# A four-unit attention and expert kernel on eight cores: every transfer from one queue, and the down weights issued later

## The chip, the cores and the metric

One Trainium2 chip, 8 cores. Every core runs the same program on its own eighth of the batch (8 of 64 sequences of 64 rows), with no exchange between cores. The metric is the device time of the slowest core in microseconds, the median of several runs. Engines are named TensorE (PE), VectorE (DVE), ScalarE (ACT), GpSimd (POOL) and SyncE (SP, which here only issues transfers).

## The reference, cut to what matters

```python
x = x + xattn_1(layernorm(x), ctx, ctx, gamma)      # 8 heads of 8 rows, softmax over 256 columns
x = x + ffn_1(layernorm(x), gate_w, bias, ...)      # router, top 4 of 16 experts, and one shared expert
x = x + xattn_2(layernorm(x), ctx, ctx, Wq, Wk, Wv, Wo)
x = x + ffn_2(layernorm(x), w1, w2, w3)             # rmsnorm, 8-bit activations, ternary weights
```

where the part that the change touches is

```python
qk = einsum('bhdq,bhdl->bhql', qh, kh) / sqrt(8)            # per head: 8 rows of q and of k
ret = einsum('bhql,bhdl->bhdq', softmax(qk), vh)
expert = silu(y @ wg.T) * (y @ wu.T) @ wd.T                 # 17 of them; wd are the down weights
```

## The kernel before

A core's 8 sequences are 4 **units** (u = 0 to 3) of two sequences, 128 rows of 256 values each. Every unit passes four stages: head attention with the context, experts, second attention, last feed-forward block.

The order of all work is written out by hand. `ORDER` (L49 to L96) holds one list for each engine; an entry such as `1A2` is unit 1, stage letter A, step 2, and `run` (L430) calls the engine's handler for each in turn. An engine does its list strictly in order, so a wait in one step holds whatever is behind it on that engine. The letters that matter here:

- `L` on SP, `load_weights` (L471): L0 to L8 are the nine groups of gate and up weights (256 KB, then 512 KB each) into four staging buffers; from L4 on, a group waits until GpSimd is done with the buffer's last user (L474). L9 is all down weights `wd` in one transfer of 2176 KB (L478). L10 is w1 and w2 (1408 KB) and waits for GpSimd's last group (L480), L11 is w3.
- `U` on ACT and POOL, `split_weights` (L599, L566): ScalarE rounds a group to the high part `wgu_h` (L605), then GpSimd subtracts it from the staged group to get the low part `wgu_l` (L569).
- `A`, attention inputs: on ACT step 2 rounds the context to its high part and step 3 the normalised rows (L617, L620); on DVE steps 2 and 3 subtract to get the low parts (L846), step 1 normalises (L840). For units 1 to 3 these parts are sent to DRAM by `send_rows` (L437), four transfers to each unit (L442, L446), because they have to change partitions.
- `P`: `fetch_rows` (L449) waits until the four have landed, and from unit 2 on also until the transposed scores of unit u - 2 are done (L455), and fetches them into `aug` with four transfers of 192 KB (L457).
- `EARLY = 1` (L467) says who issues these for which unit. For unit 1 it is ScalarE's queue: `early_rows` (L622) in the steps 1P0 and 1P1 (sends) and 1P2 (fetch). For units 2 and 3 it is SP's: the sends in steps A2 and A3 (L507) and the fetch in P0 (L511).
- `H`, head scores: TensorE computes q·k (L1184), VectorE takes their maxima (L862) and, behind the last of a unit, makes the high and low part of the maxima (L873, L874). `M` turns them (L1194 or L1197 on TensorE, L881 or L883 on VectorE). `X` is the transposed scores on TensorE (L1214, L1222) and the exponentials on ScalarE (L645), `V` the values (L1238), `K` the padded context (L636 on ScalarE).
- `I2` on DVE is a set of constants: memsets, the cast of the identity (L804) and copies of it (L806). It stands between the last `H` and `M` of unit 0.
- `Q0` on ACT sums the absolute values of w1 and w2 (L696, L698) as soon as L10 has landed; `E` and `T` are the experts' steps, whose first one for unit 0 stands right behind Q0.
- `W` on TensorE are matmuls of ones that keep it busy (L1136).

Around the place of the change, before it:

```
SP:   ... 0L3 2N1 0L9 0L4 3N0 0L6 0L5 0L7 0L8 2A2 2A3 0I0 3N1 2P0 0L10 0L11 1M0 ...
ACT:  ... 1A2 0U0 0U1 1A3 0U2 1P0 0C2 1P1 0U3 1C2 2A2 1K0 1P2 0U4 0X0 0X1 2A3 ...
POOL: ... 2A0 0U0 0U1 0U2 0U3 0U4 0U5 ...
DVE:  ... 0H6 0H7 0I2 2A2 0M0 2A1 3A0 2A3 1H0 ...
PE:   ... 0H6 1K0 0W2 0W3 0W4 0W5 0M0 0W6 0X0 ... 0V2 1H0 0V3 1H2 ... 0E0 0E1 1X0 ...
```

Of the kernel before, what the change touches and what calls it, by code (L numbers as in the profile page):

```python
# [9 lines left out]
ACT = mybir.ActivationFunctionType  # L10
AX = mybir.AxisListType  # L11

P = 128
# [19 lines left out]
class Chain:  # L33
# [14 lines left out]
RING = True  # L48
ORDER = {  # L49
    "SP": """  # L50
    0N0 0N1 1N1 2N0 0L2 1N0 0L0 0L1 0I1 0L3 2N1 0L9 0L4 3N0 0L6 0L5 0L7 0L8 2A2 2A3 0I0 3N1 2P0 0L10 0L11 1M0
    3A2 2M0 3A3 1G0 3P0 2G0 3M0 3G0 0D25 1D25 2D25 3D25
    """,
    "POOL": """
    0I0 0A0 0I1 0I2 1A0 0I3 2A0 0U0 0U1 0U2 0U3 0U4 0U5 0U6 0U7 0U8 3A0 0R0 0C0 1R0 2R0 0D2 1C0 0D17 3R0 2C0 1D2
    2D2 1D17 3C0 2D17 3D2 3D17
    """,
    "ACT": """
    0A2 0A3 0K0 0O0 1A2 0U0 0U1 1A3 0U2 1P0 0C2 1P1 0U3 1C2 2A2 1K0 1P2 0U4 0X0 0X1 2A3 0X2 0X3 0U5 0X4 0X5 0X6
    0U6 0X7 0U7 0G0 0U8 3A2 2K0 0R2 0R3 0Q0 0E0 0Q1 0E1 1X0 1X1 0T0 0T1 1X2 1X3 0E2 1X4 1X5 0E3 0T2 0Q3 0T3 0E4  # L60
    0T4 3A3 0E5 0E6 1X6 0T5 1X7 2X0 1G0 2X1 0T6 0E7 2X2 0E8 2X3 0T7 0T8 2X4 2X5 2X6 2X7 0C3 1R2 1R3 2G0 0C5 1E0
    0Q4 1E1 0C6 1T0 0Q5 1E2 1T1 2C2 1T2 1E3 1T3 1E4 3K0 1E5 1T4 1E6 2R2 1T5 1E7 1T6 2R3 1T7 1E8 0D11 0D12 2E0
    0D14 1T8 2E1 2T0 3X0 3X1 2T1 2E2 3X2 3X3 2T2 2E3 3X4 3X5 2E4 2T3 3X6 3X7 3G0 1C3 2T4 2E5 0D16 2E6 0D28 1C5
    2T5 1C6 3C2 2T6 2E7 2E8 3R2 2T7 3R3 2T8 3E0 3E1 3T0 3T1 3E2 3E3 3T2 3T3 0D24 3E4 3E5 2C3 3T4 3E6 2C5 3T5 2C6
    1D11 3E7 3T6 3E8 1D12 1D14 3T7 1D16 3T8 1D28 2D11 2D12 3C3 2D14 2D16 2D28 3C5 3C6 1D24 2D24 3D11 3D12 3D14
    3D16 3D28 3D24
    """,
    "DVE": """
    0A0 0I1 0A1 0A2 0I0 0A3 0I4 0O1 1A0 1A2 0I3 0I5 1A1 0H0 1A3 0H1 2A0 0H2 0H3 0H4 0H5 0H6 0H7 0I2 2A2 0M0 2A1
# [59 lines left out]
def program(nc, x, ctx, gamma, gate_w, bias, w_gu, w_d, w_proj, w12, w3, out):  # L129
# [25 lines left out]
    with ExitStack() as stack:  # L155
# [124 lines left out]
        def group(n):  # L280
            return slice(group_at[n], group_at[n + 1])
# [148 lines left out]
        def run(eng, handlers):  # L430
            for u, stage, *k in steps[eng]:
                if stage in handlers:
                    handlers[stage](u, *k)
# [3 lines left out]
        def send_rows(eng, u, side):  # L437

            first, second = PARTS[side][0]
            ready = (xh_ready, ch_ready)[side]  # L440
            eng.wait_ge(ready.sem, ready.at(u))
            eng.dma_start(rows[u - 1, :, :, first:second + 1:second - first, side, :].rearrange("h r c l -> (h r) c l"),  # L442
                          xs[:, side, 0, :].bitcast(F32).unsqueeze(1).to_broadcast([P, 2, L]))\
               .then_inc(rows_out[side].sem, 16)
            eng.wait_ge(low_ready[side].sem, low_ready[side].at(u))
            eng.dma_start(rows[u - 1, :, :, PARTS[side][1][0], side, :].rearrange("h r l -> (h r) l"),  # L446
                          xs[:, side, 1, :].bitcast(F32)).then_inc(rows_out[side].sem, 16)

        def fetch_rows(eng, u):  # L449
            for side in range(2):  # L450
                eng.wait_ge(rows_out[side].sem, rows_out[side].at(u - 1, 1))
            if u == 1:
                eng.wait_ge(pool_constants.sem, ROWS_READY)
            else:
                eng.wait_ge(s2_ready.sem, s2_ready.at(u - 2, 7))  # L455
            for g in range(4):
                eng.dma_start(aug[u % 2][32 * g:32 * g + 24, :, :, :].rearrange("r s a l -> r s (a l)").bitcast(F32),  # L457
                              rows[u - 1, 4 * g:4 * g + 4, :, :, :, :].rearrange("s r c a l -> (r c) s (a l)"))\
                   .then_inc(aug_in[u % 2].sem, 16)

        def send_maxima(eng, u):
            eng.wait_ge(mt_copied.sem, mt_copied.at(u))
            for i in range(2):
                eng.dma_start(qaug[u % 2][24 + i:P:32, :, :].bitcast(F32), mT[16 * i:16 * i + 16, :])\
                   .then_inc(max_in.sem, 16)

        EARLY = 1  # L467

        @block.sync
        def _(sp):  # L470
            def load_weights(_, k):  # L471
                if k < NG:
                    if k >= 4:
                        sp.wait_ge(split_l.sem, k - 3)  # L474
                    n = group_at[k + 1] - group_at[k]
                    sp.dma_start(stage_at[k % 4][:, 0:n], w_gu[:, group(k)]).then_inc(gu_in[k].sem, 16)
                elif k == NG:
                    sp.dma_start(wd[:, :, :], w_d).then_inc(wd_in.sem, 16)  # L478
                elif k == NG + 1:
                    sp.wait_ge(split_l.sem, NG)  # L480
                    sp.dma_start(stage[:, 0:4 * HID], w12).then_inc(w12_in.sem, 16)
                else:
                    sp.wait_ge(tail_zeroed.sem, 1)
                    sp.dma_start(w3s[:, 0:(HK - 1) * L].rearrange("p (c n) -> p c n", n=L),
                                 w3[0:(HK - 1) * P, :].rearrange("(c p) n -> p c n", p=P)).then_inc(w3_in.sem, 16)
                    sp.dma_start(w3s[0:HR, (HK - 1) * L:HK * L], w3[(HK - 1) * P:HID, :]).then_inc(w3_in.sem, 16)

            def constants(_, k):
                if k == 0:
                    sp.dma_start(gamma_b[:, :], gamma.partition_broadcast(P)).then_inc(const_in.sem, 16)  # L490
                    sp.dma_start(gw[:, :, :], gate_w).then_inc(const_in.sem, 16)
                    sp.dma_start(bias_b[:, :], bias.partition_broadcast(P)).then_inc(const_in.sem, 16)
                if k == 1:
                    sp.wait_ge(pool_constants.sem, PROJ_ZEROED)
                    for b in range(2):
                        r = slice(D * b, D * b + D)
                        sp.dma_start(proj[r, 0:3, r], w_proj[:, 0:3, :]).then_inc(proj_in.sem, 16)
                        sp.dma_start(proj[r, 3 + b, :].rearrange("p (a n) -> p a n", a=2), w_proj[:, 3:5, :])\
                          .then_inc(proj_in.sem, 16)

            def inputs(u, k):
                if k == 0:
                    sp.dma_start(xr[u][:, :], x_u[u]).then_inc(x_in[u].sem, 16)
                else:
                    sp.dma_start(cx[u][:, :], c_u[u]).then_inc(c_in[u].sem, 16)

            def attention_inputs(u, k):  # L507
                if u > EARLY and k in (2, 3):
                    send_rows(sp, u, 3 - k)

            def operands(u, _):  # L511
                if u > EARLY:
                    fetch_rows(sp, u)

            def maxima(u, _):
                send_maxima(sp, u)

            def quotient_rows(u, _):
                sp.wait_ge(od_copied.sem, od_copied.at(u))
                sp.wait_ge(x1_ready.sem, x1_ready.at(u - 1))  # L520
                for g in range(4):
                    for half in range(2):
                        at = 32 * g + 16 * half
                        sp.dma_start(taken[at:at + 16, :, :], od_sb[32 * g:32 * g + 32, half * L:(half + 1) * L])\  # L524
                          .then_inc(taken_in.sem, 16)

            def last_block(u, k):
                if k == 25:
                    sp.wait_ge(xo_ready.sem, xo_ready.at(u))
                    sp.dma_start(o_u[u], xr[u][:, :]).then_inc(out_sent.sem, 16)  # L530

            run("SP", {"L": load_weights, "I": constants, "N": inputs, "A": attention_inputs, "P": operands,
                       "M": maxima, "G": quotient_rows, "D": last_block})
            sp.wait_ge(out_sent.sem, out_sent.at(NU - 1))
# [55 lines left out]
        def _(act):  # L590
# [16 lines left out]
            def attention_inputs(u, k):  # L607
# [10 lines left out]
                else:  # L618
                    act.wait_ge(xn_ready.sem, xn_ready.at(u))
                    act.copy(xs[:, 0, 0, :], xn[:, :]).then_inc(xh_ready.sem, 1)  # L620

            def early_rows(u, k):  # L622
                if k < 2:
                    send_rows(act, u, 1 - k)
                else:
                    fetch_rows(act, u)

            def values_in(u, k):
                src = score_buffer(u, "K", k)[:, 0, :]
# [107 lines left out]
            def last_block(u, k):  # L737
# [18 lines left out]
                if k == 24:  # L756
                    for i, (a, b) in enumerate(((0, HA), (HA, HK - 1))):
                        src = score_buffer(u, "D", 24)[:, i, 0:HA * P // 2].bitcast(BF16)
                        act.wait_ge(hbt_ready.sem, hbt_ready.at(u, i))
                        if i == 1:  # L760
                            act.copy(hbT[p][0:HR, b, :], src[0:HR, (b - a) * P:(b - a + 1) * P])
                        act.copy(hbT[p][:, a:b, :].rearrange("p a b -> p (a b)"), src[:, 0:(b - a) * P])\
                           .then_inc(hbt_copied.sem, 1)

            run("ACT", {"O": operand_rows, "U": split_weights, "A": attention_inputs, "P": early_rows, "K": values_in,
                        "X": exponentials, "G": quotient_rows, "R": router, "E": expert, "T": turned,
                        "Q": weights_quantised, "C": second, "D": last_block})

# [706 lines left out]
```

## Time and profile before

| what | us |
|---|---|
| median of 3 runs (lowest, highest) | 226.16 (225.56, 226.2) |
| the profiled execution | 224.6 |
| its span, slowest core (0) | 222.6 |
| spans of the eight cores | 219.6 to 222.6 |
| TensorE busy, core 0 | 193.4 (87%) |
| VectorE busy | 164.4 (74%) |
| ScalarE busy | 111.4 (50%) |
| GpSimd busy | 38.4 (17%) |

A span is the time from the first to the last instruction of a core; what lies around it is in the device time only. Starts are counted from the span's start on that core. A group of instructions in the trace has its start, its busy time, the engine, the line, what it writes and reads, how often, and in brackets the idle time before it with what ended it. An engine name with a q (SPq, ACTq) is the engine's queue issuing a transfer.

### The profile page before, as it was taken

Reading aid. Unit: us, or ns where it says so; the run is one execution under the profiler, and the core shown is the slowest. Engines: PE = TensorE matmul, PEld = TensorE weight load, DVE = VectorE, ACT = ScalarE, POOL = GpSimd, SP = SyncE. Lnnn points to the kernel's source line nnn. Section 1 sums busy time; section 2 is a strip of 40 time slices with the busy share of each in tenths; the row PEclk is TensorE's granted clock in tenths of the full one; section 3 lists DMA queues with packets and bytes.
Section 4 is the critical chain, followed back from the end, with each engine's and each line's share of the span. In section 5 each row is a group of like instructions: output and inputs, shape, how many; then the busy total and the mean of one; then the engine's idle time right before and its main releaser. Section 6 shows DMA issues by size and latency. Waiting matters only on the chain.

```text
span 222.6 us, 3967 instructions; the slowest of 8 cores (219.6 to 222.6 us)
## 1 busy us (share of the span) xinstructions
PE 193.4 (87%) x1384; PEld 138.6 (62%) x1384; DVE 164.4 (74%) x450; ACT 111.4 (50%) x232; POOL 38.4 (17%) x43
## 2 busy tenths in 40 slices
PE   1768699966899999979989999999999999977784
PEld 0645574454657765646767777666867777854562
DVE  4896940299884996487899996624788779999873
ACT  3556458731778138666652345845542433533341
POOL 7428744580000000020000100000000010110100
PEclk9965555699679999999999999999999999999999
DMA  6999999568500002250100000001000000000001
GB/s 116 253 286 324 271 245 201 162 141 264 178 27 0 0 0 82 58 133 8 42 0 1 0 9 0 1 3 30 18 3 0 1 0 4 0 0 24 0 27 47
DMA packets 10139, 16.46 MB, mean 74 GB/s; under 512 B 2024, under 2 KB 7560, under 8 KB 9864
## 3 DMA queue, kind: packets, MB, share of 16 engines
q1 hardware_dynamic: 8856, 14.64, 23.8%
q10 hardware_dynamic: 1264, 1.57, 3.1%
q8 instruction: 11, 0.18, 0.4%
q14 instruction: 8, 0.07, 0.1%
HBM read 12.44 MB, written 2.88 MB: 69 GB/s over the span
## 4 chain that ended last, share of the span: by engine, by line
PE 50%; DVE 27%; issue 5%; DMA 5%; SPq 5%; ACT 5%; POOL 1%; ACTq 0%; DVEq 0%
PE GU L1287 15%; DVE mneg L862 9%; PE Y L1307 8%; PE OD L1238 6%; SPq L524 4%; DVE taken L894 3%; PE S L1214 3%; PE GU L1295 2%; DMA proj<-in_w_proj 2%; PE GU L1319 2%; DVE work L955 2%; DMA taken<-od_sb 2%; PE OD L1136 2%; PE S L1391 2%; ACT kmask L725 1%
## 5 line engine op out<-in xcount | busy, mean ns | idle before, releaser
L1287 PE MATMUL GU<-wgu_h,yT_split 128*128 128x512 f32 (+1 forms) x144 | 53.2, 418 | 0.3
L1307 PE MATMUL Y<-wd,work 128*128 128x256 f32 x136 | 35.1, 385 | 0.1
L862 DVE TENSOR_REDUCE mneg<-S 128x4 f32<-128x1024 f32 x27 | 32.1, 1219 | 2.4 <-PE S L1184 2.3
L1287 PEld LDWEIGHTS GU<-wgu_h,yT_split 128*128 128x128 f32 x144 | 27.6, 196 | 9.7 <-issue 2.4
L645 ACT ACTIVATE E<-S 128x1024 f32<-128x1024 f32 x30 | 29.7, 1026 | 7.5 <-PE S L1214 5.3
L1287 PE MATMUL GU<-wgu_l,yT_split 128*128 128x512 f32 (+1 forms) x72 | 28.3, 393 | 0.0
L1307 PEld LDWEIGHTS Y<-wd,work 128*128 128x128 f32 x136 | 23.9, 191 | 4.1 <-issue 0.8
L682 ACT ACTIVATE work<-GU 128x256 f32<-128x256 f32 (+1 forms) x36 | 13.4, 373 | 24.2 <-PE GU L1287 24.2
L939 DVE SCALAR_TENSOR_TENSOR work<-work,GU 128x256 f32<-128x256 f32 (+1 forms) x36 | 14.5, 402 | 12.6 <-ACT work L682 12.5
L691 ACT COPY work<-GU 128x256 f32<-128x256 f32 (+1 forms) x36 | 12.9, 362 | 21.1 <-PE GU L1295 20.7
L569 POOL TENSOR_TENSOR wgu_l<-late,wgu_h 128x1024 fp32r<-128x1024 f32 (+1 forms) x9 | 19.9, 2238 | 10.4 <-ACT wgu_h L605 10.4
L955 DVE SCALAR_TENSOR_TENSOR work<-work,cw,GU 128x128 f32<-128x128 f32 x64 | 19.3, 344 | 0.9
L1238 PE MATMUL OD<-E,vpad 128*32 128x256 f32 x256 | 19.6, 434 | 0.0
L560 POOL TENSOR_TENSOR c_rstd<-c_ve,mhalf 128x1 f32<-128x1 f32 x4 | 2.2, 547 | 78.1 <-DVE c_ve L830 78.1
L1287 PEld LDWEIGHTS GU<-wgu_l,yT_split 128*128 128x128 f32 x72 | 14.2, 198 | 1.7
L1295 PE MATMUL GU<-ident,work 128*128 128x128 f32 x68 | 14.0, 286 | 0.3 <-DVE work L955 0.2
L862 DVE TENSOR_REDUCE mneg<-GU 128x4 f32<-128x1024 f32 x5 | 6.1, 1219 | 10.0 <-PE S L1184 9.9
L1184 PE MATMUL S<-aug 24*128 24x256 f32 x108 | 9.6, 376 | 3.8 <-DVE mneg L862 2.2
L1295 PEld LDWEIGHTS GU<-ident,work 128*128 128x128 f32 x68 | 8.6, 142 | 5.0 <-DVE work L955 1.3
L1238 PEld LDWEIGHTS OD<-E,vpad 128*32 128x32 f32 x256 | 7.3, 119 | 6.7 <-issue 3.3
L1136 PE MATMUL Y<-ones 128*128 128x128 f32 x48 | 10.7, 366 | 0.8 <-DVE ones L780 0.8
L1214 PE MATMUL S<-aug 26*128 26x256 f32 (+1 forms) x120 | 10.4, 372 | 0.7 <-DVE yT_split L881 0.5
(206 smaller groups left out, 327.3 us busy)
## 6 DMA issues: line engine op xcount, KB each, us to landing
late<-in_w_gu SPq DMA_DIRECT2D x8, 512.0 KB, 7.1
wd<-in_w_d SPq DMA_DIRECT2D x1, 2176.0 KB, 12.6
aug<-rows SPq DMA_DIRECT2D x8, 192.0 KB
late<-in_w SPq DMA_DIRECT2D x1, 1408.0 KB, 7.9
rows<-xs SPq DMA_DIRECT2D x4, 256.0 KB, 5.2
aug<-rows ACTq DMA_DIRECT2D x4, 192.0 KB
taken<-od_sb SPq DMA_DIRECT2D x24, 32.0 KB, 1.9
late<-in_w SPq DMA_DIRECT2D x1, 640.0 KB, 7.5
```

Source lines behind the costliest of these rows:

```text
L569: pool.tensor_tensor(wgu_l[:, group(k)], stage_at[k % 4][:, 0:n], wgu_h[:, group(k)].bitcast(F32), ALU.subtract).then_inc(split_l.sem, 1)
L645: act.activation(E[m % 2][:, g0:g0 + 2, :, :].rearrange("p a b c -> p a (b c)"), score_buffer(u, "X", k)[:, :, :], ACT.Exp, scale=float(DH ...
L682: act.activation(th[m % 2][:, 0:gates], GU[m % 2][:, 0:gates], ACT.Tanh, scale=0.5)\
L862: dve.tensor_reduce(dst, score_buffer(u, "H", k)[:, :, :].rearrange("p v (c l) -> p v c l", c=2), AX.X, ALU.max, negate=True).then_inc(s1_ ...
L939: dve.scalar_tensor_tensor(g1[m % 2][:, 0:gates], th[m % 2][:, 0:gates], 1.0, GU[m % 2][:, 0:gates], ALU.add, ALU.mult).then_inc(g1_ready. ...
L955: ins = dve.scalar_tensor_tensor(h[m % 2][:, i * P:(i + 1) * P], g1[m % 2][:, i * P:(i + 1) * P], cw[u % 2][:, e:e + 1], GU[m % 2][:, (2 + ...
L1136: pe.matmul(idle, ones[:, :], ones[:, :], start=True, stop=True)
L1214: ins = pe.matmul(dst[i][:, v, c * L:(c + 1) * L], kaug[u % 2][r, s, c * P:(c + 1) * P], qaug[u % 2][r, s, :], start=True, stop=(u > 0))
L1238: ins = pe.matmul(OD[32 * g:32 * g + 32, half], vpad[u % 2][:, c, at:at + 32], E[m % 2][:, g, c, :], start=(s == 0 and c == 0), stop=(s % ...
L1287: ins = pe.matmul(GU[m % 2][:, 0:width], b[:, c, :], a[:, at:at + width], start=(i == 0), stop=(i == len(parts) - 1))
L1295: ins = pe.transpose(GU[m % 2][:, i * P:(i + 1) * P], h[m % 2][:, i * P:(i + 1) * P], ident[:, :])
L1307: ins = pe.matmul(Y[:, 0:L], hT[m % 3][:, i * P:(i + 1) * P], wd[:, e, :], start=(e == 0), stop=(e == NX - 1))
```

## The change

The sends of unit 1's rows go from ScalarE's queue to SyncE's, in the place where the down weights were issued; unit 1's fetch goes to SyncE's queue behind weight group 4; the down weights are issued behind unit 2's fetch. The lists of DVE, PE and POOL are the same.

```diff
 "SP":
-    0N0 0N1 1N1 2N0 0L2 1N0 0L0 0L1 0I1 0L3 2N1 0L9 0L4 3N0 0L6 0L5 0L7 0L8 2A2 2A3 0I0 3N1 2P0 0L10 0L11 1M0
-    3A2 2M0 3A3 1G0 3P0 2G0 3M0 3G0 0D25 1D25 2D25 3D25
+    0N0 0N1 1N1 2N0 0L2 1N0 0L0 0L1 0I1 0L3 2N1 1A2 1A3 0L4 3N0 1P0 0L6 0L5 0L7 0L8 2A2 2A3 0I0 3N1 2P0 0L9 0L10 0L11
+    1M0 3A2 2M0 3A3 1G0 3P0 2G0 3M0 3G0 0D25 1D25 2D25 3D25
 "ACT":
-    0A2 0A3 0K0 0O0 1A2 0U0 0U1 1A3 0U2 1P0 0C2 1P1 0U3 1C2 2A2 1K0 1P2 0U4 0X0 0X1 2A3 ...
+    0A2 0A3 0K0 0O0 1A2 0U0 0U1 1A3 0U2 0C2 0U3 1C2 2A2 1K0 0U4 0X0 0X1 2A3 ...
...
-        EARLY = 1
-
...
             def attention_inputs(u, k):
-                if u > EARLY and k in (2, 3):
+                if u > 0 and k in (2, 3):
                     send_rows(sp, u, 3 - k)

             def operands(u, _):
-                if u > EARLY:
-                    fetch_rows(sp, u)
+                fetch_rows(sp, u)
...
-            def early_rows(u, k):
-                if k < 2:
-                    send_rows(act, u, 1 - k)
-                else:
-                    fetch_rows(act, u)
-
...
-            run("ACT", {"O": operand_rows, "U": split_weights, "A": attention_inputs, "P": early_rows, "K": values_in,
+            run("ACT", {"O": operand_rows, "U": split_weights, "A": attention_inputs, "K": values_in,
```

## Rows read from the trace of the kernel before

**Rows 1.** Spans and mean granted TensorE clock of the cores
```profile
core 0: 222.6 us, clock 0.916
...
core 2: 219.9 us, clock 0.944
```
**Rows 2.** Timeline of ScalarE: unit 1's first exponentials, core 0, then core 2
```profile
63.13 1.94 ACT L645 ACTIVATE E<-S 128x1024 f32<-128x1024 f32 x2 [0.35 <-PE S L1214]
...
60.33 1.93 ACT L645 ACTIVATE E<-S 128x1024 f32<-128x1024 f32 x2
```
**Rows 3.** The page's 40 slices of 5.6 us, in tenths: clock and DMA, core 0
```profile
PEclk9965555699679999999999999999999999999999
DMA  6999999568500002250100000001000000000001
```
**Rows 4.** Chain of waits, core 0: start us, us, what
```profile
28.44 0.43 DVE yT_split L881
...
42.97 4.47 DVE mneg L862 x4
```
**Rows 5.** Timeline of ScalarE and its queue, core 0: start us, us, what
```profile
25.32 0.44 ACT L636 COPY vpad<-S 128x128 f32<-128x128 f32 x2 [0.55 <-PE S L1168]
26.36 2.09 ACTq L457 DMA_DIRECT2D aug<-rows  x4
28.49 1.05 ACT L605 CAST wgu_h<-late 128x1024 fp32r<-128x1024 f32 x1 [2.73 <-issue]
```
**Rows 6.** Timeline of SyncE's queue, core 0
```profile
9.94 0.44 SPq L478 DMA_DIRECT2D wd<-in_w_d  x1
19.57 0.33 SPq L476 DMA_DIRECT2D late<-in_w_gu  x1
...
24.18 8.15 SPq L476 DMA_DIRECT2D late<-in_w_gu  x4
...
43.23 1.57 SPq L457 DMA_DIRECT2D aug<-rows  x4
```
**Rows 7.** DMA issues, core 0: count, KB each, median us from issue to landing
```profile
late<-in_w_gu SPq DMA_DIRECT2D x8, 512.0 KB, 7.1
wd<-in_w_d SPq DMA_DIRECT2D x1, 2176.0 KB, 12.6
```
**Rows 8.** Timeline of GpSimd, core 0: groups 0 to 3, then group 4
```profile
18.27 8.20 POOL L569 TENSOR_TENSOR wgu_l<-late,wgu_h 128x512 fp32r<-128x512 f32 x4
29.62 2.36 POOL L569 TENSOR_TENSOR wgu_l<-late,wgu_h 128x1024 fp32r<-128x1024 f32 x1 [3.15 <-ACT wgu_h L605]
```
**Rows 9.** Timeline of VectorE, core 0
```profile
26.98 0.18 DVE L873 CAST work<-mneg 128x32 fp32r<-128x32 f32 x1
27.20 0.19 DVE L874 TENSOR_TENSOR work<-mneg,work 128x32 fp32r<-128x32 f32 x1
...
27.76 0.23 DVE L804 CAST ident_bf<-ident 128x128 bf16<-128x128 f32 x1
```
**Rows 10.** Timelines: VectorE and GpSimd of core 6, then of core 5
```profile
25.65 1.18 DVE L873 CAST work<-mneg 128x32 fp32r<-128x32 f32 x1
...
18.60 8.19 POOL L569 TENSOR_TENSOR wgu_l<-late,wgu_h 128x512 fp32r<-128x512 f32 x4
...
28.69 2.39 DVE L840 TENSOR_SCALAR xn<-xr,a_mv,a_rstd 128x256 f32<-128x256 f32 x1
...
28.58 2.35 POOL L569 TENSOR_TENSOR wgu_l<-late,wgu_h 128x1024 fp32r<-128x1024 f32 x1 [1.54 <-ACT wgu_h L605]
```
**Rows 11.** Busy time in stretches of 5 us, core 0: engines, clock, DMA share, GB/s
```profile
10.00:15.00 5.00, 2.32 (x13) 1.85 (x13) 4.59 (x14) 2.75 (x6) 1.65 (x2) 0.74 1.02 288
50.00:55.00 5.00, 3.23 (x32) 2.40 (x32) 4.79 (x9) 0.35 (x1) 0.55 (x1) 1.00 0.78 250
```
**Rows 12.** Timeline of TensorE, core 0: last scores of unit 0 on S
```profile
39.12 0.42 PE L1222 MATMUL S<-yT_split 8*128 8x256 f32 x4
```
**Rows 13.** Timeline of ScalarE, core 2
```profile
55.70 1.38 ACT L696 ACTIVATE w1q<-late 128x1408 bf16<-128x1408 f32 x1 [1.78 <-DMA late<-in_w]
```

More of the change, by code:

```diff
@@ L58 @@
     "ACT": """
[L59 to L66, printed above, removed]
+    0A2 0A3 0K0 0O0 1A2 0U0 0U1 1A3 0U2 0C2 0U3 1C2 2A2 1K0 0U4 0X0 0X1 2A3 0X2 0X3 0U5 0X4 0X5 0X6 0U6 0X7 0U7 0G0
+    0U8 3A2 2K0 0R2 0R3 0Q0 0E0 0Q1 0E1 1X0 1X1 0T0 0T1 1X2 1X3 0E2 1X4 1X5 0E3 0T2 0Q3 0T3 0E4 0T4 3A3 0E5 0E6 1X6
+    0T5 1X7 2X0 1G0 2X1 0T6 0E7 2X2 0E8 2X3 0T7 0T8 2X4 2X5 2X6 2X7 0C3 1R2 1R3 2G0 0C5 1E0 0Q4 1E1 0C6 1T0 0Q5 1E2
+    1T1 2C2 1T2 1E3 1T3 1E4 3K0 1E5 1T4 1E6 2R2 1T5 1E7 1T6 2R3 1T7 1E8 0D11 0D12 2E0 0D14 1T8 2E1 2T0 3X0 3X1 2T1 2E2
+    3X2 3X3 2T2 2E3 3X4 3X5 2E4 2T3 3X6 3X7 3G0 1C3 2T4 2E5 0D16 2E6 0D28 1C5 2T5 1C6 3C2 2T6 2E7 2E8 3R2 2T7 3R3 2T8
+    3E0 3E1 3T0 3T1 3E2 3E3 3T2 3T3 0D24 3E4 3E5 2C3 3T4 3E6 2C5 3T5 2C6 1D11 3E7 3T6 3E8 1D12 1D14 3T7 1D16 3T8 1D28
+    2D11 2D12 3C3 2D14 2D16 2D28 3C5 3C6 1D24 2D24 3D11 3D12 3D14 3D16 3D28 3D24
     """,
```

## The prediction

> **What bounds the kernel now.** I read the cores first. The slowest, core 0, takes 222.6 us and core 2 takes 219.9 [rows 1]. Then the start of unit 1's exponentials: 63.13 us on core 0 and 60.33 on core 2 [rows 2]. That gap is 2.80 us and the gap of the spans is 2.7, so everything behind that point takes the same time on both (about 159.5 us), and the time of the kernel is set by when the slowest core gets there. The change lies wholly ahead of it, so only the first 63 us have to be worked out.
>
> In those, the DMA row of the 40 slices is full (9) from slice 2 to slice 7 and the clock row is at half from the third slice to the seventh [rows 3]. A full DMA row invites the thought that transfers bound this stretch. The chain of waits says otherwise: on core 0 it goes through VectorE's CAST of unit 0's maxima (L881, 28.44), then TensorE and ScalarE, then VectorE's reductions of unit 1 from 42.97 [rows 4]. No transfer stands in it between 13 us and the end of the unit-1 reductions. Unit 1's own head scores begin when TensorE reaches them in its written order, behind unit 0's values, and TensorE's order isn't changed. So unit 1's operands in place sooner buy nothing by themselves.
>
> **Part 1: unit 1's rows leave ScalarE's queue.** Four sends (0.4 to 0.6 us of issue each) and four fetches (2.09 us together) go, with their waits. The fetch is what matters: ScalarE finished its vpad copies at 25.76, its queue then waited and issued until 28.45, and only then came the split of weight group 4, at 28.49 [rows 5]. Group 4 was issued at 19.57 [rows 6] and such a load takes a median of 7.1 us to land, with a backlog ahead of it [rows 7]. Without the 2176 KB of the down weights in front it should land by about 25 us (bounds 23 to 26.7). Then ScalarE does group 4 from 25.8 to 26.8 instead of 28.5 to 29.5. ScalarE's next work, the first exponentials, waits for TensorE until 30.4, so ScalarE's own gain is hidden: nothing.
>
> GpSimd is what the freed ScalarE triggers. It subtracts group 3 until 26.47 and then idles until 29.62, where group 4 comes (2.36 us) [rows 8]. After the change group 4 follows at about 26.9 (26.8 plus the 0.08 us lag seen at 29.54 to 29.62) and runs until 29.2. In exactly that stretch VectorE has the short operations that lead to the second scores: the cast L873 at 26.98, the subtraction L874 at 27.20, the cast L804 at 27.76, then L806, L846 and L881 [rows 4, 9].
>
> What happens when they overlap is shown by rows of other cores. On core 6 the same L873 started at 25.65 and took 1.18 us instead of 0.18; it ended at 26.83, just as GpSimd's group 3 ended at 26.79. On core 5 the TENSOR_SCALAR L840 started at 28.69, behind a subtraction that GpSimd ran from 28.58 to 30.93, and took 2.39 us, ending 0.15 behind it [rows 10]; the same operation lasts 0.40 on core 0. So a VectorE cast or scaling from SBUF to SBUF waits for the whole GpSimd instruction. In the kernel before, ScalarE's fetch kept group 4 out of the way of the casts by accident, and the operation caught on core 5 had slack until 32.6.
>
> Price on core 0: L873 would start at 26.98, GpSimd's group 4 holds until 29.24, so **2.25 us**. Lower bound: L873 and L874 slip in first and the cast L804 is the first one caught. It ends at 29.4 instead of 27.9: 1.5 us. L873 would have to beat GpSimd by 0.1 us for that, so I take the upper value. Upper bound: a whole instruction and its tail, 2.36 + 0.15 = 2.5. Below nothing: no row speaks for a gain, since the chain has no other entry here. If group 4 landed later than 28.3 the price would be nothing.
>
> The Trainium skill (SBUF — State Buffer, Who interferes with whom) states that VectorE's copy, cast and tensor_scalar in their two-port mode and GpSimd exclude each other for the whole instruction, whoever starts first. Rows 10 agree, with 1.18 against 0.18 us. It adds that an operation with two SBUF inputs contends with a GpSimd instruction that reads SBUF. By that, L874 and L846 are caught too, and even where L873 wins the race the price would be 2.2 us rather than 1.5; no row here shows it.
>
> Behind 28.4 us nothing soaks this up: TensorE waits for L881, and the chain then runs TensorE, ScalarE, VectorE back to back until 57 us.
>
> **Part 2: the eight transfers on SyncE's queue.** The sends of unit 1 wait for copies that end at 10.5 to 15.8 us. Queued behind them is group 4's load, which waits for GpSimd until 19.57 anyway. The fetch would go out at about 20.4 and take 2 us; behind it is group 6, issued at 24.18 before, when GpSimd is done with a buffer [rows 6]. The rows have then to be landed by 22.2. Left on the queues at 10 us are about 1 MB plus these 0.77 MB, some 6 us at the 288 GB/s of that stretch [rows 11], so they land at 18 to 20. Cost nothing; each further microsecond past 22.2 would push group 6, which ScalarE uses only at 40.5.
>
> **Part 3: the down weights behind unit 2's fetch.** Issued at 9.94 before, now behind unit 2's fetch. That fetch went out at 43.23 [rows 6], held by its rows' landing; now the last scores of unit 0 hold it, which end at 39.5 [rows 12], or 41.7 with part 1. The first use of the down weights is at 70.3 us, and they land at about 55: nothing lost there. Late next are the loads behind them: w1/w2 for ScalarE's absolute sums. The queue holds 768 + 2176 + 1408 KB, 4.46 MB. At the 288 GB/s of the weight stage that is 15.5 us [rows 11]; with 2 us to the first byte w1/w2 land at 59.2. If the fetch takes 4.3 us, as it did before (45.0 to 49.3), and the rest runs at the 250 GB/s of the second of rows 11, they land at 41.7 + 2 + 4.3 + 8.9 + 5.8 = 62.7. With the slow fetch and 288 GB/s it is 60.7, which I take. On core 2 ScalarE waited 1.78 us for this load and began at 55.70; its exponentials came 4.6 us later [rows 2, 13]. So the new limit is 65.3 (63.8 to 67.3). Part 1 alone puts core 0 at 63.13 + 2.25 = 65.4. The two limits lie beside each other, so part 3 adds nothing on the slowest core; the others are pulled up towards it, which doesn't count. If the cover of part 1 is gone, part 3 is worth what (b) says.
>
> **Sum.** 2.25 + 0 + 0 us. The profiled execution took 224.6 us, span 222.6 and 2.0 around it; by this it would take 226.85. The median of the runs is 226.16, 1.6 above the profiled one, so I forecast 226.16 + 2.25 = **228.4 us**, +1.0%.
>
> **The rivals.**
> (a) The GpSimd collision, as above: 228.4, with 227.7 if only L804 is caught. Chance 0.56.
> (b) Not slower: the collision does not happen, since group 4 lands or is granted late, or VectorE's short operations get through between GpSimd's instructions. For it: on cores 2 to 6 L873 came while GpSimd was busy and was merely late by up to 1 us. Against it: there GpSimd had no next instruction waiting. It decides if GpSimd's group 4 starts behind 28.4 us. Then everything in part 3 is 2.2 us sooner: w1/w2 land at 58.5 (57.0 to 60.5), their limit is 63.1 (61.6 to 65.1) against core 0's 63.13, and the time is 226.0 to 227, likeliest 226.2. Chance 0.22: 0.12 within 0.3%, 0.05 to either side.
> (c) The loads decide: w1/w2 land clearly later than 60.8, where they overtake part 1. At 61.9, half way from my value up to the bound, the exponentials start at 66.5, 3.4 us above before: 229.5; at the bound 230.3. For it: the down weights took 12.6 us to land before [rows 7], 8 us of them by their size at 288 GB/s. Against it: then some 1 MB stood ahead of them, as well as ScalarE's rows beside them. Chance 0.12.
> (d) The clock. Cores 0 and 2 run the same program, 2.80 us apart, with mean clocks of 0.916 and 0.944 [rows 1, 2]. A shifted start can fall either way: 225.3 if the slowest core gets full speed sooner, 231 if it loses more. Chance 0.10, half to either side.
>
> **Numbers.** A run of three spreads by 0.3% (225.56 to 226.2), about what can be told from no change. Slower by more: (a) less 0.02, (c), 0.05 of (b) and half of (d), 0.76. Within: 0.14. Faster: 0.10. The range goes from the bottom of (b), 226.1, to 230.1, above (c).
>
> **What would show it.** Right: ScalarE's group 4 at about 25.8, GpSimd without a gap between groups 3 and 4, L873 or L874 or L804 lasting 1.5 to 2.3 us, L881 at 29.9 to 30.8, and all cores' exponentials of unit 1 later by 2 or more. The wait for w1/w2 should appear on ScalarE on most cores. Wrong: L881 still at 28.4, or a GpSimd gap behind group 3; then part 1 fails. Wrong too if unit 1's exponentials shift less than L881 does: then slack that I don't see took it up.

## The result, and the profile after

The changed kernel takes 228.52 us (median of 4 runs, 228.1 to 229.42) beside 225.99 for the kernel before, timed beside it (4 runs, 225.56 to 226.2): ratio 1.012 [1.0083, 1.0157]. The brackets behind a ratio are its 95% interval. Timed again later (e9 below) it is 228.53 beside 226.02, ratio 1.0109 [1.0093, 1.0124]. In some executions the cores of one die run longer or the whole is over 1.5% above the fastest of its kernel; the ratios leave these out. The profiled execution took 228.22 us, with a span of 226.2. Functions stand about ten lines higher in the changed file, so L863, L864, L794 and L871 below are L873, L874, L804 and L881 of before.

Spans and mean granted clock of some cores, after:
```profile
core 0: 226.0 us, clock 0.893
core 1: 226.2 us, clock 0.893
```
The slowest is now core 1, with core 0 just behind it; core 0 was at 222.6 [rows 1].

**The collision.** Timelines of core 1, GpSimd and then VectorE:
```profile
18.93 10.51 POOL L565 TENSOR_TENSOR wgu_l<-late,wgu_h 128x512 fp32r<-128x512 f32 x5
...
27.14 2.33 DVE L863 CAST work<-mneg 128x32 fp32r<-128x32 f32 x1
...
30.75 0.41 DVE L871 CAST yT_split<-GU 128x256 fp32r<-128x256 f32 x1
```
GpSimd's five subtractions are one group without a gap (18.93 to 29.44), where before four were followed by 3.15 us of idling [rows 8]. The cast of the maxima starts under the fifth and ends at 29.47, 0.03 us behind it: 2.33 us for what takes 0.18 [rows 9]. On core 2, where GpSimd's group of five ends at 29.64, it is the operation behind that cast:
```profile
27.41 2.27 DVE L864 TENSOR_TENSOR work<-mneg,work 128x32 fp32r<-128x32 f32 x1
```
And on core 0 a third, GpSimd and VectorE:
```profile
27.52 2.35 POOL L565 TENSOR_TENSOR wgu_l<-late,wgu_h 128x1024 fp32r<-128x1024 f32 x1 [0.37 <-ACT wgu_h L601]
...
27.95 2.00 DVE L794 CAST ident_bf<-ident 128x128 bf16<-128x128 f32 x1
```
On every one of the eight cores exactly one operation lasts 2.00 to 2.37 us: the cast of the maxima on two, the subtraction on four, the cast of the identity on two. Whichever it is, the copy of the turned maxima (L871) starts at 30.50 in the mean of the cores, 28.23 before: 2.27 later. The chain of waits of core 1 has it as a step:
```profile
27.14 2.35 DVE work L863
...
30.75 0.42 DVE yT_split L871
```

**The queue.** Timeline of SyncE's queue, core 0:
```profile
21.19 1.57 SPq L456 DMA_DIRECT2D aug<-rows  x4
24.87 5.35 SPq L473 DMA_DIRECT2D late<-in_w_gu  x4
...
41.64 1.57 SPq L456 DMA_DIRECT2D aug<-rows  x4
43.25 0.36 SPq L475 DMA_DIRECT2D wd<-in_w_d  x1
50.74 0.36 SPq L478 DMA_DIRECT2D late<-in_w  x1
```
Unit 1's rows are fetched at 21.19 instead of 26.36 [rows 5], group 6 goes out at 24.87 instead of 24.18 [rows 6], and the down weights at 43.25. The last line is w1/w2. It doesn't follow the down weights at once: on all cores SyncE's queue waits 6.8 to 7.1 us there for GpSimd's last group. Before, the same load went out at 48.65 on core 0, also when GpSimd let it go. The page gives what each load takes to land, on core 1:
```profile
wd<-in_w_d SPq DMA_DIRECT2D x1, 2176.0 KB, 12.5
rows<-xs SPq DMA_DIRECT2D x6, 256.0 KB, 2.9
late<-in_w SPq DMA_DIRECT2D x1, 1408.0 KB, 9.0
```

**Who gets to the exponentials of unit 1 late.** ScalarE waits for w1/w2 on five cores, by 1.62 to 2.80 us; here core 3, then core 1, which does not wait:
```profile
58.56 1.38 ACT L686 ACTIVATE w1q<-late 128x1408 bf16<-128x1408 f32 x1 [2.57 <-DMA late<-in_w]
...
60.25 1.37 ACT L686 ACTIVATE w1q<-late 128x1408 bf16<-128x1408 f32 x1
...
66.27 1.02 ACT L635 ACTIVATE E<-S 128x1024 f32<-128x1024 f32 x1
```
The exponentials come at 66.27 on core 1 and 66.03 on core 0, which had 63.13 [rows 2]. The span less that start is 159.9 and 160.0, and was 159.5: on these cores next to nothing changed behind this point. The three cores that wait for no load are the latest ones (66.02 to 66.27), and they have one thing more in common. TensorE's turning of unit 0's quotients, core 1 and core 2:
```profile
48.29 3.37 PE L1240 MATMUL S<-od_sb,take 128*128 128x256 f32 x8
...
47.67 1.99 PE L1240 MATMUL S<-od_sb,take 128*128 128x256 f32 x8
```
The same eight multiplications last 3.37 us at the 1.2 GHz level and 1.99 at 2.4. Busy time in stretches (columns: PE, PEld, DVE, ACT, POOL, granted clock, DMA share, GB/s), core 1 of after:
```profile
43.00:48.00 5.00, 5.00 (x49) 2.24 (x42) 2.55 (x3) 3.60 (x5) 4.08 (x2) 0.50 0.97 182
48.00:53.00 5.00, 4.32 (x16) 3.48 (x15) 3.40 (x3) 1.38 (x4) 3.47 (x3) 0.67 0.98 322
```
The granted clock is 0.50 up to 48 us and averages 0.67 behind it, so the engine is at the lower level until about 51. The slowest core of before shows 0.99 in the stretch from 43 to 48. In this step alone the lower level costs 1.4 us. The chains of waits of core 0, after and then before, show what each part makes late there:
```profile
42.23 1.87 PE OD L1228 x16
...
51.52 1.77 DVE taken L884
```
```profile
40.27 1.86 PE OD L1238 x16
...
47.51 1.76 DVE taken L894
```
Unit 0's last values come 1.96 us later, which is the collision. VectorE's use of the turned quotients comes 4.01 later; the other 2.05 are added while TensorE is at the lower level. By the exponentials 2.90 are left (66.03 against 63.13), so 1.1 us are taken up again on the way.

### The profile page after: what moved, and what is told of

It reads as the page before. It is cut to its first block, busy times and chain, and to the rows that moved or that the text cites. A ratio compares the mean times of both kernels' runs of the same rounds, so it can differ in the third digit from the quotient of the medians.

```text
span 226.2 us, 3967 instructions; the slowest of 8 cores (222.2 to 226.2 us)
## 1 busy us (share of the span) xinstructions
PE 196.4 (87%) x1384; PEld 141.6 (63%) x1384; DVE 166.7 (74%) x450; ACT 111.4 (49%) x232; POOL 38.4 (17%) x43
## 4 chain that ended last, share of the span: by engine, by line
PE 60%; DVE 24%; ACT 5%; issue 4%; DMA 2%; SPq 2%; POOL 1%; DVEq 0%; ACTq 0%
PE GU L1277 16%; PE Y L1297 9%; PE OD L1228 7%; DVE mneg L852 7%; PE GU L1285 3%; PE S L1204 3%; DVE taken L884 2%; PE OD L1126 2%; PE Y L1126 2%; SPq L520 2%; DVE work L945 2%; ACT kmask L715 2%; PE S L1381 1%; PE S L1240 1%; PE S L1327 1%
## 5 line engine op out<-in xcount | busy, mean ns | idle before, releaser
L1277 PE MATMUL GU<-wgu_l,yT_split 128*128 128x512 f32 (+1 forms) x72 | 28.1, 390 | 0.0
L1228 PE MATMUL OD<-E,vpad 128*32 128x256 f32 x256 | 20.4, 447 | 0.0
L1285 PE MATMUL GU<-ident,work 128*128 128x128 f32 x68 | 13.8, 282 | 1.1 <-DVE work L938 0.9
L1174 PE MATMUL S<-aug 24*128 24x256 f32 x108 | 10.2, 389 | 4.6 <-DVE mneg L852 3.0
L1126 PE MATMUL Y<-ones 128*128 128x128 f32 x48 | 12.1, 408 | 1.2 <-DVE ones L770 1.2
L1174 PEld LDWEIGHTS S<-aug 24*128 24x128 f32 x108 | 6.3, 228 | 9.1 <-issue 4.2
L1126 PEld LDWEIGHTS Y<-ones 128*128 128x128 f32 x48 | 10.2, 298 | 2.7 <-DVE ones L770 1.6
```

The lines of the kernel that those rows point to most:

```text
L1126: pe.matmul(idle, ones[:, :], ones[:, :], start=True, stop=True)
L1174: ins = pe.matmul(dst[i][:, v, c * L:(c + 1) * L], qaug[u % 2][r, s, c * P:(c + 1) * P], kaug[u % 2][r, s, :], start=True, stop=True)
L1228: ins = pe.matmul(OD[32 * g:32 * g + 32, half], vpad[u % 2][:, c, at:at + 32], E[m % 2][:, g, c, :], start=(s == 0 and c == 0), stop=(s % ...
L1277: ins = pe.matmul(GU[m % 2][:, 0:width], b[:, c, :], a[:, at:at + width], start=(i == 0), stop=(i == len(parts) - 1))
L1285: ins = pe.transpose(GU[m % 2][:, i * P:(i + 1) * P], h[m % 2][:, i * P:(i + 1) * P], ident[:, :])
```

## The experiments

Two theories stood against each other: all of the loss is the collision (and part 3 is free), or late loads have a price of their own. A third, that the clock alone moved the time, stands in some of the expectations.

**e1, the collision taken out.** GpSimd waits with group 4 until VectorE has copied the turned maxima; all else is as changed.
```
+                if k == 4:
+                    pool.wait_ge(mt_copied.sem, mt_copied.at(0))
```


> The changed kernel with one more wait: GpSimd starts its subtraction of weight group 4 only when VectorE has copied unit 0's turned maxima. Collision theory: on all eight cores no VectorE operation between 26.5 and 29 us lasts over 0.5 us, the copy of the maxima is back at 28.0 to 28.6 us (29.8 to 30.8 in the changed kernel), and the time is 226.0 to 227.2, that is 1.3 to 2.5 below the changed kernel. Loads theory (the late down weights and the w1/w2 load behind them decide): the copy is back at 28.4 but the exponentials of unit 1 stay where they were in the changed kernel, and the time is 228 or more. Clock theory: no fixed relation; the time stays within 0.5 of the changed kernel.

Measured: 227.74 us, ratio 1.0095 [1.0059, 1.0131]. The collision is gone: GpSimd's group 4 follows L873, this file's copy of the maxima, and that copy is back at 28.1 to 29.1. But now ScalarE waits for w1/w2 on all eight cores, by 1.8 to 7.4 us. GpSimd, ScalarE and SyncE's queue on core 6:
```profile
29.31 2.40 POOL L567 TENSOR_TENSOR wgu_l<-late,wgu_h 128x1024 fp32r<-128x1024 f32 x1 [2.03 <-DVE yT_split L873]
...
61.42 1.38 ACT L688 ACTIVATE w1q<-late 128x1408 bf16<-128x1408 f32 x1 [7.38 <-DMA late<-in_w]
...
43.38 0.36 SPq L475 DMA_DIRECT2D wd<-in_w_d  x1
47.63 0.36 SPq L478 DMA_DIRECT2D late<-in_w  x1
```
w1/w2 go out at 47.3 to 49.3 us over the cores, sooner than in the changed kernel (50.74 and 51.08 on its cores 0 and 1), since GpSimd is done sooner, and land no sooner: at 58.2 to 61.4 against 57.7 to 61.2, on this core 13.8 us after their issue. On five cores TensorE waits as well, 1.6 to 2.7 us for the copies of unit 1's maxima. And the delay does not end at the exponentials. On the six cores where ScalarE waited over 4 us, the span less their start is 160.9 to 162.3; on the other two it is 159.1 and 159.0, as before. Stretches on core 6, then core 0 of before (columns as above):
```profile
63.00:66.00 3.00, 0.20 (x4) 0.19 (x2) 1.13 (x6) 3.00 (x6) 0.00 (x0) 0.50 0.02 5
66.00:69.00 3.00, 3.00 (x21) 2.18 (x24) 2.19 (x7) 2.50 (x6) 0.00 (x0) 0.50 0.00 0
```
```profile
66.00:69.00 3.00, 3.00 (x28) 1.82 (x21) 1.40 (x3) 2.28 (x4) 0.00 (x0) 1.00 0.02 5
```
TensorE stood nearly idle for 3 us and then ran on at the lower level; the six cores all show 0.50 from 66 to 69, the other two 1.00. The profiled execution was the slowest of the six (229.8), so its trace overstates the price. The time fell between the two ranges that were expected, 226.0 to 227.2 and 228 or more. Taking the collision away brought back less than 1 us; a second limit lay right under it.

**e2, the collision alone.** The kernel before with ScalarE's group 4 ahead of its fetch of unit 1's rows.
```
-    ... 1K0 1P2 0U4 0X0 ...
+    ... 1K0 0U4 1P2 0X0 ...
```


> The kernel before, with one swap on ScalarE alone: the split of weight group 4 goes ahead of the fetch of unit 1's rows. No transfer changes its queue, and the down weights stay early. Collision theory: if group 4 has landed by about 27 us, GpSimd's group 4 starts by 27.5 and one VectorE operation on each core lasts 1.3 to 2.4 us, the copy of unit 0's maxima comes 1.3 to 2.3 us later, and the time is 227.3 to 228.5. If group 4 lands only behind 28.3 us, nothing is caught and the time is 226. Loads theory and queue theory: nothing that they name has changed, so 226.0 within 0.5.

Measured: 227.81 us, ratio 1.007 [1.0047, 1.0093], 1.6 us by the ratio (1.1 to 2.1). All eight cores have a held operation, of 1.92 to 2.57 us with what is grouped with it, and the down weights go out early, all from the queues of before. Core 0:
```profile
26.73 2.31 DVE L873 CAST work<-mneg 128x32 fp32r<-128x32 f32 x1
```
So the collision by itself costs about 1.6 us, and needs neither the move to SyncE's queue nor the late down weights.

**e3, the late down weights alone.** The kernel before with `0L9` behind `2P0`; ScalarE keeps unit 1's rows.
```
-    0N0 ... 2N1 0L9 0L4 ... 2P0 0L10 0L11
+    0N0 ... 2N1 0L4 ... 2P0 0L9 0L10 0L11
```


> The kernel before, with the down weights alone issued behind unit 2's fetch; unit 1's rows stay on ScalarE's queue. Collision theory: ScalarE still waits for and issues the fetch first, though the rows land sooner; its 2.1 us of issue keep group 4's subtraction behind 28 us, so at most the last short operations are caught, and the time is 226.0 to 227.0. w1/w2 land at 57 to 60 us and ScalarE waits for them for 1 to 4 us on most cores. Loads theory: the wait for w1/w2 sets the slowest core as well, and the time is 227.5 or more.

Measured: 230.38 us, ratio 1.0199 [1.017, 1.0227]. This is far above the 226.0 to 227.0 of the collision theory and within the "227.5 or more" of the loads theory: with nothing ahead of L881 held by group 4 on any core it is slower than the whole change. ScalarE waits 2.2 to 7.3 us for w1/w2, and on four cores TensorE waits for the copies of unit 1's maxima as well. Core 3, SyncE's queue, ScalarE, TensorE:
```profile
44.59 0.42 SPq L478 DMA_DIRECT2D wd<-in_w_d  x1
47.59 0.36 SPq L481 DMA_DIRECT2D late<-in_w  x1
...
61.90 1.38 ACT L696 ACTIVATE w1q<-late 128x1408 bf16<-128x1408 f32 x1 [7.33 <-DMA late<-in_w]
...
64.29 0.80 PE L1214 MATMUL S<-aug 26*128 26x256 f32 x8 [4.30 <-DMA aug<-mT]
```
The load was issued at 47.59 and took 14.3 us. Unit 2's fetch goes out at 39.7 to 43.0 us over these cores and at 39.4 to 40.7 in e1, which may be why this is the dearer of the two; no run tests it.

**e4 and e10, the rows on SyncE's queue alone.** The change with the down weights put back to where they were.
```
-    ... 0L3 2N1 1A2 1A3 0L4 ... 2P0 0L9 0L10
+    ... 0L3 2N1 0L9 1A2 1A3 0L4 ... 2P0 0L10
```


> The changed kernel with the down weights back in their early place, so that only the rows' sends and the fetch of unit 1 have moved to SyncE's queue, behind the down weights. Collision theory: it depends on when group 4 lands behind the 2176 KB: where GpSimd's group 4 starts between 26.4 and 28.3 us the VectorE operation that follows is caught until it ends; I expect starts of 27 to 28.5 and the time at 227.0 to 228.5. Loads theory: w1/w2 land as in the kernel before, so 226.0 within 0.5. Queue theory (the sends on SyncE hold up the weight groups): SyncE's queue waits for the rows to land behind the down weights, until 24 to 26 us, and groups 5 to 8 come later, with no effect before 35 us.

> The kernel of e4 again (the change without its late down weights: they go out at about 9.4 us), on the same chip as e9. 228.1, ratio 1.009, from e4; the collision on seven or eight cores.

Measured: 228.13 us, ratio 1.0091 [1.0072, 1.011], and on a second chip 227.79, 1.0078 [1.0056, 1.01]. The unit-1 exponentials of e4 come at 66.25 us on its slowest core, as in the changed kernel (66.27). On core 2 VectorE's three operations got through, the last from 27.37 to 27.60, and then GpSimd:
```profile
27.78 2.56 POOL L565 TENSOR_TENSOR wgu_l<-late,wgu_h 128x1024 fp32r<-128x1024 f32 x1 [1.04 <-ACT wgu_h L601]
28.05 0.41 DVE L871 CAST yT_split<-GU 128x256 fp32r<-128x256 f32 x1
```
There the exponentials are at 61.58, the earliest of the eight.

**e6, the same with the hold of e1.**

> Only the rows on SyncE's queue (down weights early, as before the change), with the hold on group 4. Two-limits theory: equal to before within 0.3%, 225.5 to 226.7, and 1.5 to 2 us below e4, which differs by the hold alone; waits for w1/w2 under 1.5 us. Clock theory (starts shifted by a microsecond or two fall differently against the throttle): anywhere from 225 to 228, without a row that explains it.

Measured: 225.78 us (12 runs), ratio 0.9986 [0.9965, 1.0008], like before. VectorE's copy of the turned maxima is at 28.0 to 28.8 over the cores; core 2:
```profile
28.79 0.42 DVE L873 CAST yT_split<-GU 128x256 fp32r<-128x256 f32 x1
```
The same kernel without the hold is at 227.79 on this chip (e10) and at 228.13 on the other (e4): by the ratios the hold alone brings back 2.1 to 2.4 us. The eight transfers on SyncE's queue and the hold together cost nothing that can be told from noise.

**e9, the changed kernel again.**

> The changed kernel itself, timed over five rounds beside e10, to size what the late down weights add where the collision is there already. If the two limits fully overlap, both stand at about 228.1 (ratio 1.009); if the down weights add something of their own on the slowest core, this one is 0.3 to 1 us above e10.

Measured: 228.53 us, ratio 1.0109 [1.0093, 1.0124], 0.74 above e10 on the same chip. With the collision there, the late down weights add 0.4 to 0.7 us. The intervals of e9 and e10 just touch, so this difference is the least certain of the set. The four combinations:

| ratio to before | down weights early | down weights behind unit 2's fetch |
|---|---|---|
| no collision | 0.9986 (e6) | 1.0095 (e1) |
| collision | 1.0091, 1.0078 (e4, e10) | 1.012, 1.0109 (change, e9) |

Against e6 the collision alone costs 2.1 to 2.4 us and the late down weights alone 2.5; both together cost 2.8 to 3.0, not 4.6 or more. They overlap, as two limits on the same point do. The traces fit this reading: with the collision GpSimd's last group, and so the issue of w1/w2, is late anyway, and by then more of the down weights has passed (8.2 us from issue to landing on core 0 of the changed kernel, 13.8 on core 6 of e1).

**e5 and e7, the down weights directly behind weight group 8.** e5 has the change with the hold of e1; e7 is the kernel before.
```
-    ... 0L7 0L8 2A2 ... 2P0 0L9 0L10
+    ... 0L7 0L8 0L9 2A2 ... 2P0 0L10
```


> The change with both of its suspected costs taken out: GpSimd holds weight group 4 until VectorE's copy of the turned maxima (as in e1), and the down weights are issued directly behind weight group 8, at 30 to 32 us, so that they land by about 44 and are out of the way of unit 2's fetch and of w1/w2. Two-limits theory (collision and late loads each cost about as much as the whole change, and overlap): no VectorE operation of the stretch over 0.5 us, ScalarE's waits for w1/w2 under 1.5 us, unit 1's exponentials at 61 to 63.5 us on the slowest core, time 225.7 to 226.6, like before. If the held split itself is the cost in e1 (its later weight groups delay something): exponentials at 64 or later with no wait for w1/w2, 227.3 to 227.8. If the eight transfers on SyncE's queue cost: 227 or more, with a late head score of unit 1.

> The kernel before with the down weights alone moved, directly behind weight group 8 (issued at 30 to 32 us) in place of 9.9 us. Loads theory: the cost of e3 came from the down weights standing in front of w1/w2 and beside unit 2's fetch; issued at 31 they land by 44, so nothing waits: 225.5 to 226.6. ScalarE's fetch of unit 1's rows and weight group 4 find an empty queue: group 4 may land sooner, and where ScalarE's fetch then ends early, GpSimd could be let go before 28 us and collide on some cores; then 227 to 227.8. If 2176 KB beside the weight groups 5 to 8 delay those or unit 2's rows: fetch of unit 2 behind 45 us.

Measured: e5 228.21 us, ratio 1.0098 [1.0076, 1.012]; e7 ratio 1.0134 [1.0074, 1.0195]. Both times missed, though e7's expectation names the late fetch of unit 2 as a possibility. e7's ratio rests on 227.37 and 230.59 alone, and its other four lie above both (230.88 to 232.24), so its price may well be higher; the trace below is of one of the four. The down weights are out of the way of w1/w2 now, and stand in front of unit 2's rows instead. Core 7 of e5, SyncE's queue and ScalarE:
```profile
31.76 0.43 SPq L475 DMA_DIRECT2D wd<-in_w_d  x1
...
47.75 1.73 SPq L456 DMA_DIRECT2D aug<-rows  x4
...
59.01 1.38 ACT L688 ACTIVATE w1q<-late 128x1408 bf16<-128x1408 f32 x1 [1.80 <-DMA late<-in_w]
```
Core 2 of e7, the same queue:
```profile
31.25 0.43 SPq L478 DMA_DIRECT2D wd<-in_w_d  x1
...
48.79 1.57 SPq L457 DMA_DIRECT2D aug<-rows  x4
```
Unit 2's rows, sent from 31.7 and 32.2 us on, can be fetched only when they have landed in memory. With 2176 KB in front the fetch goes out at 44.8 to 47.8 us over the cores of e5 and at 45.5 to 48.8 in e7; it was 40.9 to 43.6 before, and is 41.0 to 42.1 in e6. The w1/w2 load is behind it. The profiled run of e5 was the fastest of its six (226.54), so its trace shows the push but not all of the price.

**e8, the down weights last, with the hold.**
```
-    ... 3N1 2P0 0L9 0L10 0L11
+    ... 3N1 2P0 0L10 0L11 0L9
```


> As e5, but the down weights are issued behind w1/w2 and w3 instead of behind weight group 8. Loads theory: w1/w2 no longer stand behind 2176 KB, so they land 6 to 9 us after their issue at 41 to 43 us, and ScalarE does not wait for them; the down weights land at 60 to 66, ahead of their first use at 70 us: 225.7 to 226.6. If they land later than 70, TensorE waits for them and the time goes up by that. If fetch and w1/w2 in one stretch are what costs, and not the down weights' place: waits on ScalarE of 1.5 us and more, 227 or over.

Measured: 231.84 us, ratio 1.0248 [1.0223, 1.0273]. Missed too, in a third way. On core 0 ScalarE does not wait for w1/w2; the copies of unit 1's maxima do, behind the down weights (SyncE's queue, TensorE, ScalarE):
```profile
53.73 0.58 SPq L475 DMA_DIRECT2D wd<-in_w_d  x1
...
59.85 1.27 SPq L463 DMA_DIRECT2D aug<-mT  x2
...
67.21 0.80 PE L1206 MATMUL S<-aug 26*128 26x256 f32 x8 [3.58 <-DMA aug<-mT]
...
68.04 1.94 ACT L637 ACTIVATE E<-S 128x1024 f32<-128x1024 f32 x2 [3.98 <-PE S L1206]
```
Two transfers of 16 KB, issued from 59.85 on, are used at 67.21, 7.4 us later; before it was 57.97 to 62.30, 4.3 us, with no wait for the copies. The down weights take 13.3 us to land on this core, until 67.0: the copies came with them.

**e11, as e8 but from ScalarE's queue.** `0L9` is gone from SyncE's list.
```
             if k == 2:
+                if u == 0:
+                    act.dma_start(wd[:, :, :], w_d).then_inc(wd_in.sem, 16)
                 act.wait_ge(yt_ready.sem, yt_ready.at(u))
```


> As e8 (hold on group 4, down weights last), but the down weights are issued from ScalarE's DMA queue, ahead of its copy of unit 0's turned rows, at about 48 to 51 us. In e8 the copies of unit 1's turned maxima (16 KB each) stood 3 to 6 us behind the 2176 KB, and TensorE waited for them. If what holds them is the order within SyncE's queue, they now pass: they land 2 to 3 us after their issue, TensorE waits under 1 us for them, unit 1's exponentials are at 61 to 64.5 and the time is 225.7 to 226.8. If the two queues share the 16 engines in such a way that whatever comes behind 2176 KB waits: 229.5 to 232, as e8, with waits for the same copies. In between: w1/w2, now beside the down weights, land late, and ScalarE waits for them: 227 to 229.

Measured: 232.54 us, ratio 1.0287 [1.0261, 1.0314]. Core 1, ScalarE's queue, SyncE's, TensorE, ScalarE:
```profile
50.00 0.39 ACTq L652 DMA_DIRECT2D wd<-in_w_d  x1
52.76 0.40 SPq L481 DMA_DIRECT2D late<-in_w  x1
...
59.89 1.27 SPq L463 DMA_DIRECT2D aug<-mT  x2
...
66.81 0.80 PE L1208 MATMUL S<-aug 26*128 26x256 f32 x8 [3.16 <-DMA aug<-mT]
...
66.50 1.49 ACT L696 ACTIVATE w3q<-late 128x1536 bf16<-128x1536 f32 x1 [4.54 <-DMA late<-in_w]
```
The other queue helped nothing: TensorE still waits for the small copies (1.5 to 5.3 us over the cores), w3 is late now, and on four cores ScalarE waits 5.6 to 7.7 us for w1/w2. The Trainium skill (DMA: Bandwidth & Descriptors, Issuing engines are not separate DMA queues) says that transfers started by different engines run on the same 16 DMA engines and interleave. The trace agrees, with w3 landing in 13.0 us here and 6.5 in the changed kernel. What the copies wait for has changed, though. In e8 they are used within 0.6 us of the landing of the down weights on seven cores. Here they are used 1.4 to 5.0 us behind that landing, and within 0.4 us of the landing of w3's last part, which was issued ahead of them on their own queue, on all eight. So the down weights hold them here by way of w3.

## Why the prediction was right, and where it was not

**Part 1 held, with its mechanism and its price at L871.** GpSimd runs groups 3 and 4 without a gap, or with 0.37 us where group 4 lands late; one operation of VectorE is held; L871 is 2.27 us late in the mean (forecast 2.25). On core 0 it was not the cast I had named but the last of the three. The forecast's lower value for that was 1.5, and it came to 1.97 (28.44 to 30.41): group 4 landed late enough there that GpSimd began at 27.52 rather than 26.9, and so ended later. The rule of the Trainium skill (SBUF — State Buffer, Who interferes with whom) that an operation with two SBUF inputs is held too, for which the trace of before had no row, is borne out: L864 lasted 2.27 us on four cores. Without it, four cores would have been charged 1.5. e2 and the pair e10 and e6 show the cause by itself, at 1.6 and 2.1 us of the whole time; the forecast let all of 2.25 through to the end.

**Part 2 held.** The fetch went out at 21.19 (forecast 20.4) and group 6 was issued 0.7 us later than before, with no one waiting for it. e6 puts the price within its interval around nothing.

**Part 3 came out as forecast for the kernel as changed, and failed where its cover is gone.** The fetch went out at 41.64 (41.7), w1/w2 landed at 57.7 to 61.2 (60.7 taken, 59.2 to 62.7 allowed, so some cores were earlier than that), and the waiting cores reach their exponentials by 65.87 at the latest (65.3). On the slowest cores ScalarE doesn't wait for the load at all. The path was another than I had it: I let w1/w2 follow the down weights byte by byte from 41.7, and they go out only when GpSimd's last group is done, at 50.74 on core 0, and land 8.2 us later (7.9 before). The late down weights add 0.4 to 0.7 us (e9, e10), where I had nothing.

The step that failed is in rival (b): without the collision I let w1/w2 land at 58.5, 60.5 at most, and the time be 226.2. e1 is that case. They landed at 58.2 to 60.1 on seven cores and at 61.4 on the slowest, and the time was 227.74. Two terms were missing. One is w3 (704 KB): I had summed 4.46 MB without it. In e1 it is issued 1 us behind w1/w2 on most cores, in the changed kernel 4 us behind on the slowest, and it shares the engines with them. On core 6 of e1 the fetch, the down weights, w1/w2 and w3, together 5.18 MB, run from 40.67 (the fetch) to 63.2. The rate was not the fault; the page of e1, in slices of 5.7 us, has:
```profile
GB/s 119 255 215 69 220 278 238 137 284 314 274 5 3 0 0 78 29 137 22 39 12 0 1 0 9 1 3 17 29 0 3 0 0 6 0 0 23 8 17 46
```
In the slice from 39.9 us it is 137, where the fetch is issued, and in the three behind it 284, 314 and 274, which is the 288 that I took. The other term is the 159.5 us behind the exponentials, which I held fixed: on the cores that waited long it was 160.9 to 162.3, with TensorE at the lower clock. So the chance that I gave to no change rested on a price that was wrong. Had group 4 landed late, the kernel would by e1 have been 1% slower all the same.

**The sum.** Exponentials of the slowest core at 66.27 against 65.4, 0.9 late. On core 0 it is 66.03, made up as shown above: 1.96 from the collision, 2.05 added at the lower clock, 1.1 taken up again. The forecast had the first (2.25), and neither of the others: it said that nothing soaks up the delay and left the clock to rival (d), which is at work beside (a). The span is up by 3.6 us and the median only by 2.5, since the profiled execution of before lay 1.4 under its median and that of after 0.3. That the median came so near to the forecast is in part luck: the collision brings 1.6 to 2.4 of it, and the late down weights, which I had at nothing, 0.4 to 0.7.

The late clock goes with the collision. Over the 37 executions of before that the ratios of e1 to e11 rest on, no core has a mean clock of 0.901 or less (296 cores), nor has any of e6 (96). In the changed kernel, e4, e9 and e10 it is 31 cores of 160, and the slowest core is one of them in 14 of 20 executions. The hold, which parts e6 from e4 and e10, takes away both. It is not the collision's alone, as e5 has 3 such cores of 48 with the hold in place. Why the clock rises later on some cores than on others is open; no run was made for it.

## What to carry to other kernels

Before work is taken off an engine, look at what that work was keeping apart: here ScalarE's fetch held GpSimd back for just the 3 us in which VectorE did its short operations on the critical path. If that delay is needed, write it as a wait (e6 did, at no cost) and not as a by-product. The single transfer of 2176 KB had no cheap place in the busy stretch: in all four places tried, on both queues, something issued beside or behind it was pushed by 3 to 7 us, and moving it only chose the victim (w1/w2, unit 2's rows, or 16 KB of maxima). Put such a transfer where nothing that lands in its time is needed soon, which for this kernel was the start. A late load can cost more than the wait that the trace shows for it: in e1 TensorE ran at the lower clock behind the long waits, and the rest of the span was 1.4 to 2.8 us longer. And where two limits lie side by side, a change that removes one gives back nearly nothing, so price each with the other taken away.

## What the runs showed that I had not expected

- Late down weights alone (e3) cost 4.3 us, more than the whole change with the same late load (2.5).
- A pair of 16 KB copies behind 2176 KB holds TensorE for 3.0 to 6.1 us (e8), and for 1.5 to 5.3 when the large transfer is on the other queue and w3 stands between (e11).
- Unit 1's row transfers on SyncE's queue landed in 2.9 and 2.3 us (the page's median for that queue), where ScalarE's queue beside the down weights had 8.5 and 9.4 before (core 0). In e7, where ScalarE still sends them and the down weights are later, they land in 2.2 and 2.1, and on SyncE's queue behind early down weights (e4, core 0) the medians are 7.2 and 7.8: what made them slow was the down weights, not the queue.
- Within one program the same eight multiplications took 1.97 to 1.99 us on five cores and 3.37 to 3.48 on three, by the level of the clock.
- On all cores of the changed kernel the w1/w2 load waits 6.8 to 7.1 us for GpSimd before it is even issued, so its landing is set as much by GpSimd as by the bytes ahead of it.
